# Second channel half's first keys and queries split earlier, and the loads of later head groups reordered

**Profile.** One profiled execution on the slowest core, in us unless ns is written; L12 is line 12 of the kernel. 1 busy time (PEld: TensorE's weight loads), 2 busy tenths in 40 slices (PEclk: granted clock), 3 DMA queues, 4 the chain that ended last, 5 costly groups with the idle time before them and its releaser, 6 DMA issues.

```text
span 307.5 us, 5672 instructions; the slowest of 8 cores (301.1 to 307.5 us)
## 1 busy us (share of the span) xinstructions
PE 245.6 (80%) x2240; PEld 155.8 (51%) x2240; DVE 183.9 (60%) x423; ACT 142.0 (46%) x257; POOL 68.6 (22%) x107
## 2 busy tenths in 40 slices
PE   4774765989988973509989989894999999899990
PEld 4734343766565320203433433263777886688880
DVE  3579979815965773406887899973236981131026
ACT  2221355688639451106989678654464221021121
POOL 8801290030001110001111113100272343053111
PEclk9797689799999997857999999997899999999996
DMA  7233016015334192513507539800000000000002
GB/s 166 75 88 61 4 19 26 19 51 150 84 106 116 58 192 88 178 42 107 167 12 239 166 78 277 262 1 5 0 2 4 0 0 3 4 0 0 0 2 68
DMA packets 13607, 22.46 MB, mean 73 GB/s; under 512 B 3463, under 2 KB 9767, under 8 KB 13575
## 3 DMA queue, kind: packets, MB, share of 16 engines
q1 hardware_dynamic: 7815, 10.01, 12.8%
q10 hardware_dynamic: 4672, 11.78, 12.7%
q0 software_dynamic: 1088, 0.22, 1.7%
HBM read 18.94 MB, written 3.13 MB: 72 GB/s over the span
## 4 chain that ended last, share of the span: by engine, by line
PE 54%; DMA 17%; DVE 9%; ACT 8%; issue 8%; SPq 2%; ACTq 1%; DVEq 0%
PE psum L1694 19%; DMA q_scratch<-parts 6%; PE psum L1749 6%; PE psum L1318 5%; PE psum L1301 4%; DMA k_rows_late<-k_scratch 4%; DMA q_rows<-minus_max_rows 4%; PE psum L1259 3%; DMA k_scratch<-parts 3%; ACT probabilities L1132 3%; PE psum L1785 2%; PE psum L583 2%; PE psum L821 2%; PE psum L549 2%; SPq L695 2%
## 5 line engine op out<-in xcount | busy, mean ns | idle before, releaser
L1132 ACT ACTIVATE probabilities<-psum 128x1024 f32<-128x1024 f32 (+3 forms) x72 | 50.9, 742 | 41.2 <-PE psum L1301 37.8
L1182 DVE CUSTOM_DVE_ANT_0 x<-psum,causal_mask 128x410 bf16<-128x410 f32 x64 | 40.0, 634 | 36.3 <-PE psum L1259 36.0
L1071 POOL TENSOR_SCALAR_AFFINE_SELECT probabilities<-probabilities 128x256 f32<-128x256 f32 x32 | 13.9, 435 | 118.7 <-ACT probabilities L1132 118.5
L1259 PE MATMUL psum<-k_rows_early,q_rows 100*128 100x154 bf16 (+2 forms) x128 | 31.8, 307 | 7.9 <-DMA k_rows_late<-k_scratch 5.1
L1301 PE MATMUL psum<-q_rows,k_rows_early 103*128 103x512 bf16 (+1 forms) x80 | 23.5, 377 | 11.9 <-DMA q_rows<-minus_max_rows 10.4
L1185 DVE TENSOR_REDUCE max_partial<-psum 128x1 f32<-128x512 f32 (+1 forms) x48 | 29.5, 617 | 5.5 <-PE psum L1259 5.0
L124 POOL TENSOR_TENSOR gated_low<-gated_raw,gated_high 128x512 fp32r<-128x512 f32 x14 | 18.1, 1290 | 51.0 <-ACT gated_high L1531 25.5
L1318 PE MATMUL psum<-probabilities,v_rows 128*32 128x512 f32 (+3 forms) x288 | 29.1, 477 | 0.2
L1694 PE MATMUL psum<-gelu_low,h_T_rounded 128*128 128x512 f32 x64 | 25.0, 391 | 1.9 <-issue 1.9
L1259 PEld LDWEIGHTS psum<-k_rows_early,q_rows 100*128 100x128 bf16 x128 | 11.3, 99 | 29.5 <-DVE max_partial L1182 8.7
L1694 PE MATMUL psum<-gated_low,h_T_rounded 128*128 128x512 f32 x64 | 25.2, 393 | 0.4 <-issue 0.4
(11 more groups left out here) (232 smaller groups left out, 517.1 us busy)
## 6 DMA issues: line engine op xcount, KB each, us to landing
h_T_raw<-in_h_T ACTq DMA_DIRECT2D x16, 512.0 KB, 4.5
w_T_raw<-in_w_T ACTq DMA_DIRECT2D x6, 512.0 KB, 6.6
k_scratch<-parts SPq DMA_DIRECT2D x4, 384.0 KB, 8.5
x<-in_x SPq DMA_DIRECT2D x1, 1024.0 KB, 7.3
q_scratch<-parts SPq DMA_DIRECT2D x2, 384.0 KB, 9.6
k_rows_early<-k_scratch SPq DMA_DIRECT2D x3, 252.0 KB
q_rows<-q_scratch SPq DMA_DIRECT2D x3, 192.0 KB
k_rows_late<-k_scratch SPq DMA_DIRECT2D x3, 192.0 KB
```

Of the source, the lines that this page charges most:

```text
L1071: gp.affine_select(out=block, in_=block, compare_op=ALU.is_ge, fill=0.0, base=0, pattern=[[0, 2], [1, P]], channel_multiplier=-1).then_inc ...
L1132: act.activation(PR[:, gs % RPS, pr, :, off:512], m.ps[:, b0:b0 + 2, off:512], ACT.Exp).then_inc(e_dn, 1)
L1182: v.tensor_tensor_reduce(masked[k % 2][:, 0:width], bank, m.mask[:, mask:mask + width], 1.0, LOWEST, ALU.add, ALU.max, mxp[:, h, tiles, c] ...
L1259: mm = nc.tensor.matmul(m.ps[:, bank, col:col + kn], Q[0:MASKED, HG * n + h, P * i:P * i + P], keys(m, MASKED, HG * n + h, k0, kn), start= ...
```

**Starting point.**

| what | value |
|---|---|
| time, median of 3 (lowest to highest) | 310.74 us (308.82 to 310.74) |
| profiled execution, its time and its span | 309.25 us, 307.5 us |
| PE, DVE, ACT busy over the span | 80%, 60%, 46% |
| DMA in the chain that ended last | 17% of the span |
| SyncE's queue q1 | 7815 packets, 10.01 MB |
| granted TensorE clock, mean of each core | 0.898 to 0.930 |

**Reference program.**

```python
x = layernorm(x + conv_block(x))                  # state-space convolution, layernorm inside
q = x @ Wq;  k, v = split(concat(ctx, x) @ Wkv)   # 16 heads of 16
dots = q @ k.T * 16 ** -0.5                       # 1024 queries, 154 + 1024 keys
dots = where(j > i + 154, -inf, dots)
x = layernorm(x + (softmax(dots) @ v) @ Wout + bout)
x = layernorm(x + ffn(x))                         # five ternary weights, silu and exact gelu
```

**Modification.** Three things move together. The three casts and two take-offs of k1 and qa1 leave the stretch of group 0's maxima and are done in the norms' stage, between those of k0 and qa0 and the turns, ahead of qb0 and kl0. SyncE writes c1 and k1 before qb0 and kl0. And it issues the early keys of group 2 before the queries of group 1, and the early keys of group 3 before the last two writes (qb1, kl1) and no longer between group 2's and group 3's last loads. No arithmetic and no transfer is added or dropped.

```diff
@@ -403,13 +403,13 @@
 
             act.activation(table[:, :], m.eps[:, 0:1], ACT.Exp)
         m.load_exp_table = load_exp_table
-        context, half, copy = m.context_parts, m.first_half_parts, m.turn_copy
+        context, half, more, copy = m.context_parts, m.first_half_parts, m.second_channels_parts, m.turn_copy
         for step, *args in ((deviation, 0, 0), (deviation, 0, 1), (context, act, 0), (deviation, 1, 0), (context, act, 1),
                             (deviation, 1, 1), (normalise, 0), (normalise, 1), (context, act, 2), (copy, act, 0),
                             (deviation, 0, 2), (deviation, 0, 3), (high, 0), (high, 1), (copy, act, 1), (deviation, 1, 2),
                             (half, act, 0), (deviation, 1, 3), (normalise, 2), (normalise, 3), (half, act, 1),
-                            (copy, act, 2), (high, 2), (high, 3), (copy, act, 3), (half, act, 2), (copy, act, 4),
-                            (copy, act, 5)):
+                            (copy, act, 2), (high, 2), (high, 3), (more, act, 0), (half, act, 2), (copy, act, 3),
+                            (more, act, 1), (copy, act, 4), (copy, act, 5), (more, act, 2)):
             step(*args)
 
     def vector(v):
@@ -642,8 +642,8 @@
     qb1, kl1 = Unit("q", 1, 256, 256, 5, 1), Unit("k", 1, 512, 512, 7, 0)
 
     PROJECTED = (c0, c1, k0, qa0, k1, qa1, qb0, kl0, qb1, kl1)
-    CAST = (c0, c1, k0, qa0, qb0, kl0, k1, qa1, qb1, kl1)
-    BY_PE = (c0, c1, k0, qa0, qb0, kl0, k1, qa1, qb1, kl1)
+    CAST = (c0, c1, k0, qa0, k1, qa1, qb0, kl0, qb1, kl1)
+    BY_PE = (c0, c1, k0, qa0, k1, qa1, qb0, kl0, qb1, kl1)
     (wh, wl, _), (ch, cl, _) = m.w, m.c
     qk_mm = sem("qk_matmul_done")
     p1 = sem("part1_ready")
@@ -706,23 +706,23 @@
         sp.wait_ge(p3, done(k0, BY_PE))
         write(m.k_dram[0], CK, k0, 512, 0)
         load_keys(1, 0, 0, 2)
+        write(m.k_dram[0], 0, c1, CK, 3)
+        sp.wait_ge(p3, done(k1, BY_PE))
+        write(m.k_dram[0], CK, k1, 512, 3)
         sp.wait_ge(p3, done(qb0, BY_PE))
         write(m.q_dram, 0, qb0, 512, 1)
         sp.wait_ge(p3, done(kl0, BY_PE))
         write(m.k_dram[1], 0, kl0, 512, 2)
-        write(m.k_dram[0], 0, c1, CK, 3)
+        load_keys(2, 0, 3, 2)
         load_queries(1, 1)
         load_keys(1, 1, 2, 1)
-        sp.wait_ge(p3, done(k1, BY_PE))
-        write(m.k_dram[0], CK, k1, 512, 3)
-        load_keys(2, 0, 3, 2)
+        load_keys(3, 0, 3, 2)
         sp.wait_ge(p3, done(qb1, BY_PE))
         write(m.q_dram, 0, qb1, 512, 4)
         sp.wait_ge(p3, done(kl1, BY_PE))
         write(m.k_dram[1], 0, kl1, 512, 5)
         load_queries(2, 4)
         load_keys(2, 1, 5, 1)
-        load_keys(3, 0, 3, 2)
         load_queries(3, 4)
         load_keys(3, 1, 5, 1)
 
@@ -768,6 +768,11 @@
     def first_half_parts(act, i):
         (first_part, second_part, third_part)[i](act, k0)
         (first_part, second_part, third_part)[i](act, qa0)
+
+    def second_channels_parts(act, i):
+        (first_part, second_part, third_part)[i](act, k1)
+        (first_part, second_part, third_part)[i](act, qa1)
+    m.second_channels_parts = second_channels_parts
     m.context_parts, m.first_half_parts, m.turn_copy = context_parts, first_half_parts, turn_copy
 
     def scalar(act):
@@ -786,16 +791,10 @@
         third_part(act, kl0)
         for n in range(13, 20):
             turn_copy(act, n)
-        first_part(act, k1)
-        first_part(act, qa1)
         for n in range(20, 22):
             turn_copy(act, n)
-        second_part(act, k1)
-        second_part(act, qa1)
         for n in range(22, 24):
             turn_copy(act, n)
-        third_part(act, k1)
-        third_part(act, qa1)
         first_part(act, qb1)
         first_part(act, kl1)
         for n in range(24, 26):
@@ -879,8 +878,13 @@
     def second_half(pe):
         for unit in (k0, qa0):
             take_off(pe, unit, 1)
+        for unit in (k1, qa1):
+            take_off(pe, unit, 0)
         pe.wait_ge(m.sel_rd, len(TERM_RUNS) + len(TERMS))
-        turn(pe, 4, 8)
+        turn(pe, 4, 6)
+        for unit in (k1, qa1):
+            take_off(pe, unit, 1)
+        turn(pe, 6, 8)
         pe.wait_ge(m.tr_l, 4)
         project(pe, qb0)
         project(pe, kl0)
@@ -1340,8 +1344,6 @@
                 unit(0, u)
             if h < 2:
                 m.turn(pe, 20 + 2 * h, 22 + 2 * h)
-                for each in (m.k1, m.qa1):
-                    m.take_off(pe, each, h)
             if h == 2:
                 m.last_units(pe)
         for i in range(2):
```

**Predicted.** SyncE's DMA queue was taken as the bound. 3 us gained at group 2's rows, net of a 2 us later start, plus 2 to 3 us at the maxima rows made 5 to 6 us: 304.8 us, range 300.5 to 309.5 us.

**Outcome.** Faster: a run takes 1.0% less time than it did.

The changed kernel takes 307.0 us (median of 9 runs) where the kernel of before takes 310.56 us on the same chip. The ratio is 0.9896 with a 95% interval of 0.9851 to 0.9942, a gain of 1.0%; two of the nine runs, in which one die was slower than the other, are left out of the ratio. Its profiled execution took 306.61 us, with a span of 304.9 us on the slowest core, core 7, which was also the slowest before.

What follows compares the result with a forecast made beforehand.

Steps and rivals of the forecast that it cites:

- the maxima rows' wait was a wait for the queue: PE's 10.37 us wait: the 12 KB transfer stands behind group 3's loads, issued just ahead on SyncE's queue.
- the write of qb1 would land 2 to 3 us sooner: On SyncE's queue, qb1's write, 11.66 us, loses 2 to 3 us, no longer sharing engines with group 2's early keys.
- group 2's rows at 115 to 117 us: Group 2's rows land at about 115 to 117 us in place of 121.2 us, its late keys also 2 to 3 us shorter.
- The stop of 5.13 us for them: PE asks for group 2's rows at 118 us in place of 116 us and finds them: 3 us gained.
- group 1's late keys would be in time: Assumed in the forecast sum: no new PE hold-up ahead of group 0's scores from group 1's queries and late keys.
- the way to the other side: Group 1's queries and late keys land late, holding PE 4 us or more; maxima rows still take 11.5 us: 312 us.
- The queue drained 5.7 us sooner: SyncE's queue, when the maxima rows are issued against it, was to drain 4 to 6 us earlier.
- the maxima rows were issued 3.6 us later: Group 1's maxima rows were to be issued on SyncE's queue some 3 to 4 us earlier.
- PE's wait for them: PE's 10.37 us wait for group 1's maxima rows was to shrink by 2 to 3 us.
- The later start: Group 0's scores start about 2 us later, as ACT gets 2.6 us of casts ahead of group 0's turns.

**Why the prediction came out right, and where its sum was wrong.**

**The outcome.** The change was forecast to take 5 to 6 us off and took off 3.6 us by the medians (310.56 to 307.0 us, ratio 0.9896). The direction was right, and the time lay inside the range, 300.5 to 309.5 us. The gain is about 60% of the forecast, and its interval, 1.8 to 4.6 us, leaves the forecast out. Whether the gain is over or under 1% the interval does not decide. That the time came out near is in part luck: three steps below failed, and their errors partly cancel.

**The main cause.** SyncE's DMA queue was behind, and the change starts part of its work earlier, so that on the slowest core its last loads, group 3's rows, landed at 131.82 us in place of 137.53 us, and the maxima rows behind them 3.1 us sooner. Before, k1's write was issued at 84.24 us and SyncE stood until 93.11 us for it to land, with a DMA share of 0.17 and then 0.09. With the split made early and only c1 and k1 written ahead of qb0 and kl0, no load moved, the kernel took 307.96 us, ratio 0.9868 [0.9811, 0.9924]. With the early split and the old order of writes and loads it took 311.63 us, ratio 1.0015 [0.9983, 1.0047]. So the earlier writes are enough for the whole gain, and the two moves of loads together add nothing to it that can be measured. They are not the only way to it: group 3's early keys put ahead of the last two writes, with nothing else changed, brought the kernel of before to 308.29 us, ratio 0.9905 [0.9869, 0.9941]. The earlier writes and that one move together gave 304.77 us, ratio 0.9809 [0.9761, 0.9857]; putting group 2's early keys ahead as well, as the change does, gave about half of it back, though the two intervals just overlap.

**Why the queue is behind at all.** Late in PE's longest stop, at 132 to 136 us, the trace of before shows a DMA share of 0.13 at 51 GB/s, which is the work of 2 engines of 16. A load of key rows was three transfers whose source began with a repeated term of 3, 2 and 1 copies. Issued one transfer per term, same bytes and same order, the kernel of before took 297.71 us in place of 311.49 us, and the changed kernel 298.52 us. Once the loads are spread, the change is worth nothing that can be measured. The Trainium skill's page "DMA: Bandwidth & Descriptors", section "Why a DMA increments its semaphore by 16 and not by 1", says that a transfer runs on the largest number of engines up to 16 that divides the slowest dimension above 1 of both its sides. By that rule the two larger parts of a key load ran on 3 and 2 engines; the share of 0.13 agrees. So does the trace's count of landings: 94 for a group's nine loads, where 16 each would be 144, and 240 for the fifteen loads of the spread kernel, which is 16 each.

**That the maxima rows' wait was a wait for the queue: right.** Sent by GpSimd's queue, the 12 KB landed in 5.6 us and not 11.5 us, and the kernel of before fell to 304.9 us. The Trainium skill's page "DMA: Bandwidth & Descriptors", section "Queues, rings and completion order", says that each engine takes descriptors of one ring in order and goes round between rings. The traces agree with both halves: on SyncE's queue, in the kernel of before, the rows landed 0.2 to 0.3 us after group 3's last rows on every core, on GpSimd's at least 5.5 us before them.

**That the write of qb1 would land 2 to 3 us sooner, and group 2's rows at 115 to 117 us: wrong, and this is the first step that failed.** The write took 15.3 us in place of 11.7 us. I counted group 2's early keys as gone from beside it and overlooked that group 3's are now ahead of it. With those put back in the tail it landed in 7.1 us, and the time stayed the same, 306.92 us: what the tail saves, the write pays. Group 2's rows landed at 123.65 us on the slowest core, 2.5 us later than before, and at 118.7 us or later on every core. The stop of 5.13 us for them went, as forecast, but not for the reason given: PE asked for them only at 125.5 us, where 118 us was forecast. That this term of the sum came true is luck.

**That group 1's late keys would be in time: wrong as the likeliest case, the second step.** I had this as the way to the other side, "4 us or more". It cost PE 7.34 us, on every core at least 5.7 us, and about 2.3 us more at half clock. Group 2's early keys, issued ahead, are what it waits behind: with them behind group 1's loads the stop was gone on six of eight cores, 2.2 us at most on the others, and the kernel took 304.77 us.

**The terms that went the other way.** The queue drained 5.7 us sooner, within the 4 to 6 us forecast. But the maxima rows were issued 3.6 us later (129.84 in place of 126.25 us) and not 3 to 4 us earlier, the third step that failed. PE's wait for them lost 6.7 us where 2 to 3 us were forecast; 3.6 us of that is only PE coming later, and 3.1 us is gain. The later start was 1.2 us where 2 us were forecast. A cost that stood nowhere in the sum is a hold of ACT, which waits for all writes to scratch to land before it loads weights over their source: 2.87 us before and gone after. PE needed 1.1 us less in that stretch.

**What to carry to other kernels.**

When PE waits for a DMA, look at the DMA share of that stretch before moving the transfer: here a low share with a long wait meant that few engines carried the queue, and the shape of the access pattern was worth more than the order (4.6% against 1.0%). In a queue that is behind, as this one was, a transfer put earlier delays one that was there, so name which one and what waits for it. When a wait is gone, check whether the data came sooner or the engine asked later. A wait on the landing of writes, like ACT's before it reuses their source, belongs in the sum as well as the loads that engines read.

**What the runs showed that I had not expected.**

- The small transfer of the maxima rows was held by its own queue, not by the busy engines: 12 KB took 11.5 us behind group 3's loads, and 5.6 us from GpSimd, landing before those loads had.
- A stop can be shown as "issue". ACT's hold for the landed writes was 2.87 us before and grew to 10.21 us when group 3's early keys stood ahead of the last two writes in the kernel of before, which still gained 1%.
- Spreading cost SyncE little: six issues took 2.7 us where three took 1.9 us, and in the kernel of before with this edit the write behind them landed in 2.6 us in place of 11.7 us.
